# The D-skip term of a Mamba block: a diagonal matrix on TensorE, or a multiply and an add on GpSimd

### What is the reference?

```python
x = _L0_xattn_ref(x, ctx, ctx, mask, ...)         # 16 heads of 64, then a layer norm
x = _L1_xattn_ref(x, ctx, pad_mask, ...)          # the Mamba block, then 8 heads of 32

def _mamba2_block(...):                           # L0's output is its x
    ...
    xBC = jax.nn.silu(conv)                       # 512 + 128 + 128 channels
    xh = xBC[..., :D_INNER].reshape(b, L, H_M, HEADDIM)      # 8 heads of 64
    dbx = dt[..., None] * xh
    def step(h, inp):
        dec, u, bt, ct = inp
        h = h * dec[:, :, None, None] + u[..., None] * bt[:, None, None, :]
        y = jnp.einsum('bhpn,bn->bhp', h, ct)
        return (h, y)
    ...
    y = ys.transpose(1, 0, 2, 3) + D_skip[None, None, :, None] * xh
    u = _rms(y.reshape(b, L, D_INNER) * jax.nn.silu(z), gnorm_w)
    return resid + u @ out_proj_w
```

### What was edited?

The diagonal matrices are gone, with the four instructions that made them ahead of the loop and the four f32 matmuls per whole tile that used them; the mix now opens its bank itself. GpSimd has two new steps for each whole tile: `x_skip` multiplies x by tokens with D, right behind `x_dt`, and `skip_add` adds the result to `inter` in place, one iteration later, between `h_scale` and `state_tail`. `gate` waits for `skip_added`, and `x_move` of the next tile for `xd_ready`. D comes with the row vectors.

```diff
@@ buffers
-        skip = sb("skip", [P, JX, P])
-        x_tok, dbxt, state = (sb(n, [P, DI])[:, :] for n in ("x_tok", "dbxt", "state"))
+        x_tok, dbxt, state, xd = (sb(n, [P, DI])[:, :] for n in ("x_tok", "dbxt", "state", "xd"))
@@ gpsimd
+            def x_skip(t):
+
+                pool.wait_ge(x_moved, t + 1)
+                pool.wait_ge(skip_added, full(t))
+                pool.tensor_tensor(by_head(xd), by_head(x_tok), per_head(d_skip), ALU.mult).then_inc(xd_ready, 1)
+
+            def skip_add(t):
+                pool.wait_ge(xd_ready, full(t + 1))
+                pool.wait_ge(inter_scaled, full(t + 1))
+                pool.tensor_tensor(inter, inter, xd, ALU.add).then_inc(skip_added, 1)
...
-            pool.wait_ge(ld_cols, 16)
-            for j in range(JX):
-                pool.tensor_scalar(skip[:, j, :], ident[:, :], dk[:, j:j + 1], None, ALU.mult).then_inc(skip_ready, 1)
-            steps = [(h_scale, 2), (state_tail, 4), (halo, 2), (residual, 1), (seg_in, 3),
-                     (u_scale, 4), (x_weight, 3), (x_dt, 3), (y0_scale, 1), (x2_scale, 4), (x_tail, 3)]
-            last_steps = [(h_scale, 2), (state_tail, 4), (halo, 2), (seg_in, 3), (u_scale, 4), (x_dt, 3),
+            steps = [(h_scale, 2), (skip_add, 4), (state_tail, 4), (halo, 2), (residual, 1), (seg_in, 3),
+                     (u_scale, 4), (x_weight, 3), (x_dt, 3), (x_skip, 3), (y0_scale, 1), (x2_scale, 4), (x_tail, 3)]
+            last_steps = [(h_scale, 2), (skip_add, 4), (state_tail, 4), (halo, 2), (seg_in, 3), (u_scale, 4), (x_dt, 3), (x_skip, 3),
                           (x2_scale, 4), (x_tail, 3)]
@@ scalar, x_move
                 act.wait_ge(dbx_ready, full(t))
+                act.wait_ge(xd_ready, full(t))
@@ vector, gate
-                dve.wait_ge(inter_scaled, full(t + 1))
+                dve.wait_ge(skip_added, full(t + 1))
@@ tensor, mix
-                pe.wait_ge(skip_ready, JX)
-                for j in range(JX):
-                    pe.matmul(y_ps[:, j * P:(j + 1) * P], xbc[:, t % 3, j, :], skip[:, j, :], start=(j == 0), stop=False)
                 for g in (1, 0):
                     pe.wait_ge(mix_ready[g], full(t + 1))
                     for hd in range(g * HM // 2, (g + 1) * HM // 2):
                         m = pe.matmul(y_ps[:, hd * DP:(hd + 1) * DP], seg[:, t % 2, hd * P:(hd + 1) * P],
-                                      dbx[:, t % FULL, hd * DP:(hd + 1) * DP], start=False, stop=(hd == HM // 2 - 1))
+                                      dbx[:, t % FULL, hd * DP:(hd + 1) * DP], start=(hd == HM // 2), stop=(hd == HM // 2 - 1))
```

More of the change, by code:

```diff
@@ L65 @@
 COLS = {}
-for _name, _n in (("bv", J0), ("bk", J0), ("bq", J0), ("nw", KD), ("gw", JX), ("lw", KD), ("lb", KD), ("dk", JX), ("cb", JALL),
+for _name, _n in (("bv", J0), ("bk", J0), ("bq", J0), ("nw", KD), ("gw", JX), ("lw", KD), ("lb", KD), ("cb", JALL),
                   ("cw", JALL * TAPS)):
@@ L69 @@
 ROWS = {}
-for _name, _n in (("gamma", D), ("beta", D), ("bo", D), ("dt_bias", HM), ("A_log", HM), ("bounds", 2)):
+for _name, _n in (("gamma", D), ("beta", D), ("bo", D), ("dt_bias", HM), ("A_log", HM), ("D_skip", HM), ("bounds", 2)):
     ROWS[_name] = slice(sum(s.stop - s.start for s in ROWS.values()), sum(s.stop - s.start for s in ROWS.values()) + _n)
@@ L196, in build @@
         rv = sb("rv", [P, ROWS["bounds"].stop])
-        gamma, beta, bo, dtb, a_neg, bounds = (
-            rv[:, ROWS[n]] for n in ("gamma", "beta", "bo", "dt_bias", "A_log", "bounds"))
-        bv, bk, bq, nw, gw, lw, lb, dk, cb = (cols[:, COLS[n]] for n in ("bv", "bk", "bq", "nw", "gw", "lw", "lb", "dk", "cb"))
+        gamma, beta, bo, dtb, a_neg, d_skip, bounds = (
+            rv[:, ROWS[n]] for n in ("gamma", "beta", "bo", "dt_bias", "A_log", "D_skip", "bounds"))
+        bv, bk, bq, nw, gw, lw, lb, cb = (cols[:, COLS[n]] for n in ("bv", "bk", "bq", "nw", "gw", "lw", "lb", "cb"))
         cw = cols[:, COLS["cw"]].rearrange("p (j k) -> p j k", k=TAPS)
@@ L313, in build @@
             sem(n) for n in ("cs_done", "cs_exp", "total_ready", "gm_ready"))
-        dbx_ready, dbxt_ready, skip_ready = sem("dbx_ready"), sem("dbxt_ready"), sem("skip_ready")
+        dbx_ready, dbxt_ready = sem("dbx_ready"), sem("dbxt_ready")
+        xd_ready, skip_added = sem("xd_ready"), sem("skip_added")
         weight_ready = sem("weight_ready")
@@ L536, in _ @@
             pool.wait_ge(consts, 4)
-            pool.wait_ge(ld_cols, 16)
-            for j in range(JX):
-                pool.tensor_scalar(skip[:, j, :], ident[:, :], dk[:, j:j + 1], None, ALU.mult).then_inc(skip_ready, 1)
-            steps = [(h_scale, 2), (state_tail, 4), (halo, 2), (residual, 1), (seg_in, 3),
-                     (u_scale, 4), (x_weight, 3), (x_dt, 3), (y0_scale, 1), (x2_scale, 4), (x_tail, 3)]
-            last_steps = [(h_scale, 2), (state_tail, 4), (halo, 2), (seg_in, 3), (u_scale, 4), (x_dt, 3),
+            steps = [(h_scale, 2), (skip_add, 4), (state_tail, 4), (halo, 2), (residual, 1), (seg_in, 3),
+                     (u_scale, 4), (x_weight, 3), (x_dt, 3), (x_skip, 3), (y0_scale, 1), (x2_scale, 4), (x_tail, 3)]
+            last_steps = [(h_scale, 2), (skip_add, 4), (state_tail, 4), (halo, 2), (seg_in, 3), (u_scale, 4), (x_dt, 3), (x_skip, 3),
                           (x2_scale, 4), (x_tail, 3)]
-            whole_only, carried_only = {x_dt, seg_in, u_scale, x2_scale}, {x_tail, state_tail}
+            whole_only, carried_only = {x_dt, x_skip, skip_add, seg_in, u_scale, x2_scale}, {x_tail, state_tail}
             run_steps(FIRST, steps, whole_only, carried_only)
@@ L1434 @@
                                + [columns(i[f"L1_xattn_{n}"]) for n in ("m_norm_w", "gnorm_w", "ca_ln_w", "ca_ln_b")]
-                               + [columns(np.repeat(i["L1_xattn_D_skip"], DP)), columns(i["L1_xattn_conv_b"])]
+                               + [columns(i["L1_xattn_conv_b"])]
                                + [conv_w], axis=1),
@@ L1451, in of_core @@
         limit = np.float32(np.finfo(np.float32).max if half else 0.0)
-        rows = [i[f"L0_xattn_{n}"] for n in ("gamma", "beta", "bo")] + [i[f"L1_xattn_{n}"] for n in ("dt_bias", "A_log")]
+        rows = [i[f"L0_xattn_{n}"] for n in ("gamma", "beta", "bo")] + [i[f"L1_xattn_{n}"] for n in ("dt_bias", "A_log", "D_skip")]
         arrays = dict(weights)
```

### What did one profiled run look like?

How to read it: one execution, slowest core, us unless ns; L and a number is a source line. 1 busy time by engine, 2 the same in 40 slices (tenths; PEclk the granted TensorE clock), 3 DMA queues, 4 the chain that set the end, 5 groups by cost and what they waited for, 6 DMA issues and landing times.

```text
span 242.8 us, 3803 instructions; the slowest of 8 cores (240.5 to 242.8 us)
## 1 busy us (share of the span) xinstructions
PE 226.5 (93%) x1197; PEld 174.1 (72%) x1197; DVE 182.5 (75%) x438; ACT 119.1 (49%) x335; POOL 64.0 (26%) x133
## 2 busy tenths in 40 slices
PE   7998999998979989999989979999997999999994
PEld 6985886767659759669667657677875768777773
DVE  6469686776879589699699599898766899855460
ACT  0084141339356557656657557538435762544311
POOL 9400080121020140240240170480273054211100
PEclk9999999999997999999999999999999999999999
DMA  5999700100010010010020000000000000000000
GB/s 120 306 264 341 251 24 0 48 21 25 0 49 0 0 45 4 0 45 3 1 45 0 24 1 0 22 3 0 0 3 1 1 0 24 0 2 22 0 22 22
DMA packets 5762, 10.54 MB, mean 43 GB/s; under 512 B 1520, under 2 KB 4208, under 8 KB 5232
## 3 DMA queue, kind: packets, MB, share of 16 engines
q1 hardware_dynamic: 5456, 10.27, 14.2%
q10 hardware_dynamic: 288, 0.05, 0.1%
HBM read 9.79 MB, written 0.52 MB: 42 GB/s over the span
## 4 chain that ended last, share of the span: by engine, by line
PE 49%; DVE 22%; DMA 8%; ACT 7%; issue 7%; SPq 3%; POOL 3%; DVEq 0%; POOLq 0%; ACTq 0%
PE ps L1155 14%; DMA wl<-in_l 8%; PE ps L1176 7%; DVE xbc L931 5%; PE ps L1138 3%; PE ps L1103 3%; PE ps L1327 3%; ACT dbxt L618 3%; PE ps L1299 3%; DVE mx L768 2%; PE ps L1197 2%; PE ps L1148 2%; PE ps L1285 1%; PE ps L1319 1%; DVE xbc L797 1%
## 5 line engine op out<-in xcount | busy, mean ns | idle before, releaser
L1155 PE MATMUL ps<-vo,pT 128*128 128x256 f32 (+1 forms) x200 | 47.0, 382 | 1.0 <-ACT pT L565 1.0
L1155 PEld LDWEIGHTS ps<-vo,pT 128*128 128x128 f32 (+1 forms) x200 | 36.9, 192 | 8.3 <-issue 4.0
L931 DVE SCALAR_TENSOR_TENSOR xbc<-raw,cols,xbc 128x128 f32<-128x128 f32 x132 | 39.6, 362 | 0.8 <-ACT xbc L668 0.4
L1138 PE MATMUL ps<-qk,xT 128*128 128x462 f32 (+1 forms) x96 | 37.1, 508 | 0.6 <-DVE qk L976 0.6
L1176 PEld LDWEIGHTS ps<-hnT,w_in 128*128 128x128 f32 x180 | 22.7, 202 | 7.6 <-issue 4.6
L1176 PE MATMUL ps<-hnT,w_in 128*128 128x128 f32 x180 | 25.2, 292 | 3.0 <-ACT qk L701 2.0
L1138 PEld LDWEIGHTS ps<-qk,xT 128*128 128x128 f32 x96 | 18.1, 190 | 13.6 <-issue 11.0
L559 ACT ACTIVATE sc<-sc 128x462 f32<-128x462 f32 (+1 forms) x32 | 16.4, 529 | 22.1 <-DVE sc L774 21.7
L456 POOL TENSOR_SCALAR st<-st 128x1 f32<-128x1 f32 x24 | 4.9, 204 | 60.7 <-ACT junk_u L654 24.4
L774 DVE TENSOR_TENSOR sc<-ps,mx 128x462 f32<-128x462 f32 (+1 forms) x32 | 17.9, 559 | 2.3
L768 DVE TENSOR_REDUCE mx<-ps 128x6 f32<-128x462 f32 (+1 forms) x32 | 17.6, 550 | 2.2 <-PE ps L1142 1.3
(11 more groups left out here) (169 smaller groups left out, 435.4 us busy)
## 6 DMA issues: line engine op xcount, KB each, us to landing
w_in<-in_in_proj SPq DMA_DIRECT2D x1, 1288.0 KB, 22.5
wk<-in_Wk SPq DMA_DIRECT2D x4, 256.0 KB, 6.7
wqT<-in_WqT SPq DMA_DIRECT2D x2, 512.0 KB, 9.2
xT<-in_xT SPq DMA_DIRECT2D x8, 128.0 KB, 2.1
wv<-in_Wv SPq DMA_DIRECT2D x1, 1024.0 KB, 15.1
wo<-in_Wo SPq DMA_DIRECT2D x1, 1024.0 KB, 17.5
wl<-in_l SPq DMA_DIRECT2D x1, 1024.0 KB, 19.2
xb<-in_x SPq DMA_DIRECT2D x8, 128.0 KB, 2.4
```

Of the source, the lines that this page charges most:

```text
L931: dve.scalar_tensor_tensor(x, raw[:, j, k - 1:k - 1 + P], cw[:, j, k - 1:k], x, ALU.mult, ALU.add).then_inc(done, 1)
L1138: pe.matmul(ps[g][:, 0:w], xT[:, k, :], qk0[:, k, h0 * SK:h0 * SK + w], start=(k == 0), stop=False)
L1155: m = pe.matmul(acc, pT[0:rows, k, :], vo[0:rows, k * D:(k + 1) * D], start=(k == 0), stop=(k == len(kts) - 1))
```

### What were the times without the change?

| what | value |
|---|---|
| time, median of 2 runs | 245.09 us (244.69 to 245.49) |
| time of the profiled execution | 244.51 us |
| its span, slowest core | 242.8 us (cores 240.5 to 242.8) |
| busy: PE, PEld | 226.5 us (93%), 174.1 us (72%) |
| busy: DVE, ACT, POOL | 182.5 us (75%), 119.1 us (49%), 64.0 us (26%) |
| chain that ended last, by engine | PE 49%, DVE 22%, DMA 8%, ACT 7%, issue 7%, SPq 3%, POOL 3% |
| granted TensorE clock, slowest core | 0.993 of full speed |

### What did the forecast say?

It took the chain of waits between TensorE and VectorE, no single engine, to bound the last 90 us. A loss of about 3 us and a gain of about 2 us summed to +1 us: 246.0 us, range 243.2 to 248.8.

### Faster or slower?

New time over old: 1.0243, so slower.

| | before | after |
|---|---|---|
| time, median | 244.88 us (10 runs) | 250.34 us (11 runs) |
| ratio | 1 | 1.0243 (95% interval 1.0207 to 1.0278) |
| span of the profiled execution, slowest core | 242.8 us | 247.9 us (cores 245.7 to 247.9) |
| mean granted TensorE clock, by core | 0.993 to 1.000 | 0.978 to 0.985 |
| busy PE / DVE / POOL | 226.5 / 182.5 / 64.0 us | 226.0 / 181.6 / 73.3 us |

The account below looks back on a forecast made before the run.

Parts of the forecast that it names:

- No term for TensorE's clock: Last 90 us: the sum counted about 2 us gained and 3 us lost, with nothing for a change of TensorE's clock.
- the first tile's diagonal matmuls ran in a gap: First whole tile: the mix waits 0.45 us more for VectorE's masked matrix after them, so removing them is worth nothing.
- The loss by waits: Whole tiles: two added GpSimd instructions each, 1.07 us apiece, hold VectorE up; loss about 3 us.
- ahead of the layer norm's scale: First whole tile: x_skip stands ahead of y0_scale, so layer norm, masked matrix and mix start about 0.8 us later.
- ahead of the second tile's gate: Second tile: skip_add falls beside VectorE's convolution and norm work and delays state_tail, about 0.5 us.
- x_skip of a later tile: Last two tiles: x_skip costs perhaps 0.8 us together.
- the first tile's skip_add: First tile: skip_add falls beside VectorE's convolution and norm work and delays state_tail, about 1 us.
- The gain: Whole tiles: four f32 matmuls fewer each, 4.2 us of TensorE in all, of which about 2 us comes back.
- the last tile's: Last tile: VectorE's gate waits 1.83 us for the mix, so nearly all of the 1.05 us of matmuls comes back.
- the two tiles between: Two tiles between first and last: removing the matmuls gains 0.7 and 0.3 us.
- The rival: Third tile's taps come free, giving 2 us, and hold-ups fall into VectorE's idle time: about 242.5 us; no separate chance.

### Why was the prediction wrong?

The change made the kernel slower because its two GpSimd instructions per whole tile hold up VectorE, TensorE then stands idle behind VectorE, and its clock falls to half. The two steps alone, with the diagonal matmuls kept, gave a ratio of 1.0224, against 1.0243 for the whole change. The clock is about half of it: with idle matmuls filling TensorE's two gaps the time went from 250.34 to 247.42 us, while the waits for GpSimd stayed as they were. The remaining 1% (ratio 1.0101) is the waits themselves, less what the removed matmuls gave. Of the two instructions the multiply of x by D, which stands ahead of the layer norm's scale, costs the more. From the first whole tile's residual add to the last add most cores took 85.1 us with the matmuls removed and nothing added, 87.8 us with the add to `inter` alone on top, 89.1 to 90.7 us (five of eight cores) with the multiply alone, and 89.8 us with both, so the two costs do not add up.

- **No term for TensorE's clock: the step that failed.** The prediction's sum had only waits and busy time. It looked at the gap of 0.45 us ahead of the first tile's mix, lengthened it by 0.8 us of GpSimd and by the 1.05 us of matmuls, and priced that at the delay alone. The trace of the changed kernel has 2.35 us idle there and a granted clock of 0.50 (1.2 GHz) right behind, and another such fall behind a wait of 1.94 us at the second tile: together they cost 2.2 us in the comparison of starts (0.55 and 1.63 us) and 2.9 us by the run with the gaps filled. The Trainium skill, page "TensorE: Matmul & The Clock Gate", section "What's actually happening", says that "the default state is throttled, and activity releases the throttle"; the trace agrees: with the same waits filled with matmuls the clock was 1.00 from 100 to 210 us on all eight cores.
- **That the first tile's diagonal matmuls ran in a gap, so that removing them was worth nothing, was half right.** In time they cost nothing there, but they kept TensorE busy. With them taken away and nothing added, the gap grew from 0.45 to 1.44 us and the clock fell behind it on seven of eight cores, and the kernel gained only 0.3% (ratio 0.9968), 0.7 us where the prediction had 2 us over the whole kernel.
- **The loss by waits, forecast at about 3 us, was about right.** The traces add up to 0.92 us (`x_skip`, GpSimd's multiply by D, ahead of the layer norm's scale, forecast 0.8), 0.67 us (`skip_add`, its add to `inter`, ahead of the second tile's gate, forecast 0.5), 0.86 us (the same at the third tile, not forecast) and 0.63 us (x_skip of a later tile beside the softmax multiply, forecast 0.8 for two), 3.1 us in all. That the total fits is in part luck: the first tile's skip_add, forecast at 1 us, costs nothing once the clock stays up. From the first tile's masked matrix to the z projection behind it took 9.2 us before the change, 9.8 us after it, and 8.9 us after it with the gaps filled. The 0.86 us that was not forecast stands in its place.
- **The gain, forecast at 2 us over three tiles, was too large.** Only the last tile's shows, 0.89 us, where nearly 1.05 us was forecast; the 1 us for the two tiles between did not come. With the matmuls taken away and nothing added, the stretch from the first tile's z projection to the third tile's turning of u took 40.7 us, as before. In the changed kernel, at the second tile the mix still waited 0.20 us for VectorE's masked matrix, and the third tile's gate waited for skip_add and the state's decay, not for the mix.
- **The rival, that the convolution's taps at the third tile would come free of GpSimd and the time be 242.5 us, happened in its first half only.** The eight taps did go from 4.63 to 2.18 us, but skip_add and the state's decay then stood between `inter` and the gate, and the masked input of the next tile ran beside it. From the start of `inter` to the gate's end took 6.2 us instead of 3.5.

Sum by the prediction: +3 and -2 us. Sum by the traces: +3.1 us of waits, +2.2 us of clock, -0.9 us, which is 4.4 us between the two profiled executions, and 0.6 us between their cores before the change acts. The 4.4 us is not the chance of one pair of cores: from the first whole tile's residual add to the last add all eight cores took 85.4 to 85.5 us before, and seven of eight 89.8 to 89.9 us after (the eighth, with two falls of the clock in a row at the second tile, 91.5 us). The ratio of all runs says 6 us for the slowest of eight cores. In the profiled executions four cores of the changed kernel had one more fall at 72 to 78 us, ahead of where the change acts, and one core of the kernel before; whether that is chance stays open.

Not settled: whether some order on GpSimd exists that costs nothing. One other order was measured (ratio 1.018, 1.0083 to 1.0276), and it only moved the waits.

### What carries over to other kernels?

An engine that is a quarter busy isn't free: a new instruction on it is paid for where another engine's next step stands behind it in its queue, and where the two stretch each other by running side by side. Before work is taken off TensorE, see whether it lies in a gap. If it does, it costs nothing and may be what keeps the clock up; if the same change also lengthens the gap, price half-speed work behind it, here 1.7 us of full-speed time per fall. Where a wait on TensorE can't be avoided, idle matmuls that end before it does are cheap: twelve of them gave back 2.9 us.

### What did the runs show of the hardware that was not expected?

- GpSimd and VectorE slow each other down, not only VectorE. GpSimd's multiplies of 128x512 mostly take 1.04 us; one does even beside VectorE's layer-norm instruction, which is then the one that is stretched, 1.19 us instead of 0.48 us. GpSimd's add of the same size, begun 0.2 us after a VectorE instruction with two operands in SBUF, took 1.85 us at the first whole tile, and VectorE's norm multiply, begun while it ran, 1.36 us instead of 0.35 us. An add that reads one operand from PSUM, beside the state's decay, took its usual 0.69 us. The Trainium skill, "GPSIMD Engine Reference", section "1. Specifications", says that GpSimd's SBUF interfaces are shared with VectorE and that there is contention with instructions in a two-port mode or with two SBUF inputs; the trace agrees for the instructions named here.
- The clock fell behind gaps of 2.35 us and 1.44 us on TensorE, but not on every core: of eight cores that ran the same program without the matmuls, seven fell behind the 1.44 us. In the changed kernel each fall lost 1.7 us of full-speed time; one core had two in a row at the second tile, 3.4 us. Matmuls of 1.05 us in the first gap, with GpSimd's two steps in place, did not keep the clock up on five of eight cores; 1.95 us of them did on all eight.
